# Another order of work inside an attention pair, and expert results scattered to token rows instead of gathered: a two-layer recurrent and mixture-of-experts kernel

## What was changed

Two parts. **Layer 0.** Each token's scattered row becomes 130 floats wide: behind the 128 features stand the two row numbers where its first- and second-choice result belong. `ys0_dram` is laid out by token (row 0 takes empty slots), so all of it is zeroed first (8 DMAs of 512 KB instead of one of 64 KB). After each unit POOL sends the two tiles of `slots0_y` to their tokens' rows by an indirect DMA each, the second after the first has landed; the row numbers are copied into one of two small buffers (`keep_ids`), and SP loads the next unit only after that. SP's 40 stores and POOL's 64 gathers go; at the end SP loads 8 groups of 4 tiles for each choice, 16 plain DMAs of 256 KB, and `sum_rows` waits by group. Scratch tensors of attention move into the end of the wider buffer. **Attention.** The transposed reciprocals move from the bank `ps_v` to the bank `ps_ctx`, and all three engines take another order.

```diff
-            sp.dma_start(ys0_dram[SLOTS0:, :], zeros[:, 0:P]).then_inc(zeroed0, 16)
+            for i in range(2 * NTOK // 1024):
+                sp.dma_start(ys0_dram[1 + i * 1024:1025 + i * 1024, :].rearrange("(p r) d -> p (r d)", p=P),
+                             zeros[:, 0:1024]).then_inc(rows_cleared, 16)
...
                 sp.wait_ge(x0_turned, g + 1)
+                sp.wait_ge(ids_kept, g + 1)
                 load_unit((g + 1) % (UNITS0 * E0))
-                sp.wait_ge(y0_out, g + 2)
-                sp.dma_start(ys0_dram[bass.ds(g * 256, 256), :].rearrange("(s p) d -> p s d", p=P),
-                             slots0_y[:, :, :]).then_inc(y0_stored, 16)
+            sp.wait_ge(y0_stored, 32 * UNITS0 * E0)
+            for g in range(NG):
+                for k, dst in enumerate((xn_tok, second)):
+                    row = 1 + k * NTOK + 512 * g
+                    if g:
+                        sp.wait_ge(gathered0[k], 16 * g)
+                    sp.dma_start(dst[:, 4 * g:4 * g + 4, :],
+                                 ys0_dram[row:row + 512, :].rearrange("(n p) d -> p n d", p=P)).then_inc(gathered0[k], 16)
...
-            for n in range(NT):
-                for k, dst in enumerate((xn_tok, second)):
-                    if n:
-                        pool.wait_ge(gathered0[k], 16 * n)
-                    nc.gpsimd.indirect_dma_start(dst[:, n, :], None, ys0_dram,
-                                                 bass.IndirectOffsetOnAxis(ap=slot_from[:, n, k:k + 1], axis=0)) \
-                        .then_inc(gathered0[k], 16)
+            def keep_ids(g):
+                pool.wait_ge(x0_in, 16 * (g + 1))
+                nc.gpsimd.tensor_copy(row_ids[:, g % 2, :, :], slots0_x[:, :, P:W0].bitcast(I32)).then_inc(ids_kept, 1)
+            keep_ids(0)
+            for g in range(UNITS0 * E0):
+                pool.wait_ge(y0_out, g + 2)
+                pool.wait_ge(ids_kept, g + 1)
+                for c in range(2):
+                    k = (g % UNITS0 * 2 + c) // (CAP0 // P)
+                    if c:
+                        pool.wait_ge(y0_stored, 32 * g + 16)
+                    nc.gpsimd.indirect_dma_start(ys0_dram, bass.IndirectOffsetOnAxis(ap=row_ids[:, g % 2, c, k:k + 1], axis=0),
+                                                 slots0_y[:, c, :], None).then_inc(y0_stored, 16)
+                    if c == 0 and g + 1 < UNITS0 * E0:
+                        keep_ids(g + 1)
+                pool.wait_ge(y0_stored, 32 * g + 32)
+                pool.sem_inc(rows_sent, 1)
```

ScalarE's order for pair `p`:

```diff
-                    if not early:
-                        rsums_out(p - 1, not (first and j == 1))
-                        probs_out(p - 1, 1, not (first and j == 1))
                     exps(p, j, 0, not early)
                     exps(p, j, 1, not early)
+                    if not early:
+                        rsums_out(p - 1, not (first and j == 1))
                     probs_out(p, 0, not early)
+                    probs_out(p, 1, not early)
```

TensorE's order for pair `p`:

```diff
                     both_scores(j)
-                    if not early:
-                        turn_rsums(p - 1, p + 1 + x)
-                        turn_probs(p * 2 - 1, p - 1, 1, not (first and j == 1))
                     if not (first and j < 2):
                         project(p - 2, (j - 2) % PAIRS, None if first else b)
-                    if not early:
-                        pe.wait_ge(rsumsT_ready, p)
                     v_mm_(b + (j + 1) // PAIRS, (j + 1) % PAIRS, p + 1, x)
                     if not early:
-                        values(p - 1, (j - 1) % PAIRS, x, not (first and j == 1))
-                    turn_probs(p * 2, p, 0, not early)
+                        values(p - 1, (j - 1) % PAIRS, not (first and j == 1))
+                        turn_rsums(p - 1)
+                    for a in range(2):
+                        turn_probs(p * 2 + a, p, a, not early)
                     qk_mm(b + (j + 2) // PAIRS, (j + 2) % PAIRS, p + 2, x)
```

VectorE's order for pair `p`:

```diff
+                    if not (first and j < 2):
+                        normalise(p - 2)
+                    values_out(p, j, x, not (first and j < 2))
                     for a in range(2):
                         dve.wait_ge(scores_done, p * 2 + a + 1)
...
                     side_work(b, j, x, (0, 1))
-                    if not early:
-                        normalise(p - 1)
-                    values_out(p + 1, (j + 1) % PAIRS, x, not early)
                     invert_sums(p, j)
                     side_work(b, j, x, (2, 3))
+                    spread_sums(p, not early)
```

More of the change, by code:

```diff
@@ L26 @@
 SLOTS0 = 2 * CAP0 * E0
+W0 = P + 2
 UNITS0 = 2 * CAP0 // 256
@@ L274, in build @@
         y0_stored = sem("y0_stored")
+        ids_kept = sem("row_ids_kept")
+        rows_cleared = sem("rows_cleared")
+        rows_sent = sem("rows_sent")
         up_ready = sem("up_ready")
@@ L708, in rsums_out @@
                     act.wait_ge(normed, p)
-                nc.scalar.copy(rsumsT[:, :], ps_v[:, T:2 * T]).then_inc(rsumsT_ready, 1)
+                nc.scalar.copy(rsumsT[:, :], ps_ctx[:, T:2 * T]).then_inc(rsumsT_ready, 1)
             def exps(p, j, a, waits):
@@ L807, in turn @@
                 for s in range(4):
-                    last = nc.tensor.transpose(ps_t[g % 2][:, 128 * s:128 * s + 128], xn_tok[:, 4 * g + s, :], ident)
+                    last = nc.tensor.transpose(ps_t[g % 2][:, 128 * s:128 * s + 128], (xn0, xn_tok)[layer][:, 4 * g + s, :], ident)
                 last.then_inc(turned, 1)
@@ L876, in turn_rows @@
                 for s in range(2):
-                    last = nc.tensor.transpose(ps_rows[:, P * s:P * s + P], slots0_x[:, s, :], ident)
+                    last = nc.tensor.transpose(ps_rows[:, P * s:P * s + P], slots0_x[:, s, 0:P], ident)
                 last.then_inc(x0_turned, 1)
@@ L1037, in turn_probs, with turn_rsums, values @@
                 last.then_inc(tr_done, 1)
-            def turn_rsums(p, last_v):
+            def turn_rsums(p):
                 pe.wait_ge(recip_done, p + 1)
-                pe.wait_ge(v_ready, last_v)
                 for i in range(2):
-                    last = nc.tensor.transpose(ps_v[:, T + P * i:T + P * i + P],
+                    last = nc.tensor.transpose(ps_ctx[:, T + P * i:T + P * i + P],
                                                rsums[:, i, :, :].rearrange("p a d -> p (a d)"), ident)
                 last.then_inc(rsums_turned, 1)
-            def values(p, j, x, waits):
+            def values(p, j, waits):
                 if waits:
@@ L1175, in attend_half @@
                     turn_slots(0, 0, 0)
-                values(p - 1, PAIRS - 1, x, True)
+                values(p - 1, PAIRS - 1, True)
+                turn_rsums(p - 1)
                 if x == 0:
@@ L1705, in attend @@
                     early = first and j == 0
+                    if not (first and j < 2):
+                        normalise(p - 2)
+                    values_out(p, j, x, not (first and j < 2))
+                    if j == 2 and not first:
+                        output_out(b - 1)
                     for a in range(2):
@@ L1713, in attend @@
                     side_work(b, j, x, (0, 1))
-                    if not early:
-                        normalise(p - 1)
-                    values_out(p + 1, (j + 1) % PAIRS, x, not early)
                     invert_sums(p, j)
                     side_work(b, j, x, (2, 3))
-                    if j == 1 and not first:
-                        output_out(b - 1)
+                    spread_sums(p, not early)
                     if x and not first and 3 <= j <= 5:
@@ L1741, in attend_half @@
                 p = (b0 + HB) * PAIRS
-                normalise(p - 1)
+                for k in (2, 1):
+                    normalise(p - k)
                 output_out(b0 + HB - 1)
```

91 lines of the change are left out of this document (44 added, 47 removed).

## The program it belongs to

```python
x = L0_attn_x                       # (16, 256, 128)
xn = layernorm(x)
s = scan(xn)                        # 256 steps: a state-space cell and a GRU cell, fused by a gate
g = silu(moe(xn, top-2 of 8 experts, capacity 1.25, hidden 512))
x = x + s * g
xn = layernorm(x)
s = attention(xn, 16 heads of 64)   # softmax over 256 keys in each sequence
g = silu(moe(xn, top-8 of 160 experts, hidden 64) + shared expert)
x = x + s * g
```

## Where the time went without the edit

| | us |
|---|---|
| median of 3 runs | 2101.28 |
| profiled execution, its own time | 2119.17 |
| its span | 2117.2 |
| TensorE matmul busy | 1783.0 (84%) |
| VectorE busy | 1207.5 (57%) |
| ScalarE busy | 976.5 (46%) |
| POOL busy | 665.3 (31%) |
| mean granted TensorE clock | 0.913 |

### Profiler output for the unedited kernel

One profiled execution on the slowest core, in us unless ns is written; L12 is line 12 of the kernel. 1 busy time (PEld: TensorE's weight loads), 2 busy tenths in 40 slices (PEclk: granted clock), 3 DMA queues, 4 the chain that ended last, 5 costly groups with the idle time before them and its releaser, 6 DMA issues.

```text
span 2117.2 us, 47615 instructions
## 1 busy us (share of the span) xinstructions
PE 1783.0 (84%) x13222; PEld 1482.7 (70%) x13309; DVE 1207.5 (57%) x4595; ACT 976.5 (46%) x3034; POOL 665.3 (31%) x679
## 2 busy tenths in 40 slices
PE   5889999999999379677888788899997787777877
PEld 2556799999997258546666666699995666565656
DVE  4543445555543136777666676666663666666666
ACT  2311244444442012436566666655552555555556
POOL 0034300000003610425555565500002455555552
PEclk9988899999998569869899999999998889999989
DMA  9600011111101100301111111176663111111111
GB/s 348 259 25 32 27 35 35 40 35 35 37 27 32 47 12 5 152 12 40 45 60 38 63 41 63 49 205 197 197 197 90 33 42 36 40 40 40 41 40 29
DMA packets 154510, 149.40 MB, mean 71 GB/s; under 512 B 17044, under 2 KB 134487, under 8 KB 154199
## 3 DMA queue, kind: packets, MB, share of 16 engines
q1 hardware_dynamic: 131828, 100.99, 14.8%
q0 software_dynamic: 21760, 46.18, 7.5%
q10 hardware_dynamic: 866, 1.58, 0.2%
HBM read 71.02 MB, written 77.66 MB: 70 GB/s over the span
## 4 chain that ended last, share of the span: by engine, by line
PE 70%; another core or an unknown queue 13%; DVE 7%; issue 5%; ACT 4%; DMA 1%; DVEq 0%; ACTq 0%
PE ps_y L838 7%; PE ps_t L1056 6%; PE ps_y L1035 5%; PE ps_rec L992 4%; PE ps_y L896 4%; PE ps_up L887 4%; PE ps_up L1121 4%; PE ps_up L1022 3%; PE ps_t L1138 3%; PE ps_rec L851 3%; PE ps_rec L1013 3%; PE ps_rec L853 3%; PE ps_t L856 3%; PE ps_t L854 3%
## 5 line engine op out<-in xcount | busy, mean ns | idle before, releaser
L543 POOL DMA_INDIRECT rows_g<-ys_dram,slot x256 | 251.7, 983 | 465.1 <-DMA ys_dram<-slots_y 239.4
L531 POOL DMA_INDIRECT xs_dram<-xn_tok,slot x256 | 248.0, 969 | 205.1 <-issue 95.2
L1708 DVE TENSOR_REDUCE negmax<-ps_up 128x2 f32<-128x512 f32 x256 | 166.0, 686 | 162.4 <-remote 108.6
L717 ACT ACTIVATE probs<-ps_up,negmax 128x256 f32<-128x256 f32 x512 | 236.7, 484 | 4.4 <-issue 2.6
L1337 DVE SCALAR_TENSOR_TENSOR mixn<-ps_rec,cols_sb,th_r 128x16 f32<-128x16 f32 x256 | 59.8, 234 | 287.2 <-ACT th_r L601 122.8
L694 ACT COPY probsT<-ps_y 128x512 f32<-128x512 f32 x256 | 150.3, 587 | 158.7 <-PE ps_y L1035 86.9
L838 PE MATMUL ps_y<-zeros 128*128 128x512 bf16 x660 | 212.8, 420 | 2.3 <-issue 0.9
L1013 PE MATMUL ps_rec<-aw,xb 128*128 128x128 f32 x520 | 97.7, 316 | 112.6 <-ACT rsumsT L709 85.3
L1056 PE MATMUL ps_t<-probsT,v_sb 128*64 128x256 f32 x1024 | 159.4, 435 | 38.4 <-issue 21.1
L1035 PE MATMUL ps_y<-misc,probs 128*128 128x128 f32 x1024 | 173.2, 295 | 4.1 <-ACT probs L717 4.1
L601 ACT ACTIVATE th_r<-ps_rec 128x16 f32<-128x16 f32 x256 | 46.2, 181 | 272.0 <-PE ps_rec L851 195.2
(11 more groups left out here) (250 smaller groups left out, 4474.5 us busy)
## 6 DMA issues: line engine op xcount, KB each, us to landing
xs_dram<-zeros SPq DMA_DIRECT2D x52, 512.0 KB, 5.2
xn_tok<-xs_dram SPq DMA_DIRECT2D x88, 256.0 KB, 2.8
ys_dram<-slots_y SPq DMA_DIRECT2D x84, 256.0 KB, 2.4
slots_x<-xs_dram SPq DMA_DIRECT2D x41, 128.0 KB, 2.1
ys_dram<-slots_y SPq DMA_DIRECT2D x40, 128.0 KB, 1.8
gate<-w_gate SPq DMA_DIRECT2D x1, 5120.0 KB, 15.9
down<-w_down SPq DMA_DIRECT2D x8, 640.0 KB
w_sb<-w POOLq DMA_DIRECT2D x16, 256.0 KB, 4.8
```

The lines of the kernel that those rows point to most:

```text
L531: nc.gpsimd.indirect_dma_start(xs_dram, bass.IndirectOffsetOnAxis(ap=slot[:, n, k:k + 1], axis=0), xn_tok[:, n, :], None).then_inc(scatter ...
L543: nc.gpsimd.indirect_dma_start(rows_g[:, i % 16, :], None, ys_dram, bass.IndirectOffsetOnAxis(ap=slot[:, i // TOPK1, i % TOPK1:i % TOPK1 + ...
L717: nc.scalar.activation(probs[:, a, i, :], ps_s[a][:, T * i:T * i + T], ACT.Exp, bias=negmax[:, a, i:i + 1], accum_out=sums[:, j % 4, i, a: ...
L1708: V.tensor_reduce(negmax[:, a, :], ps_s[a][:, :].rearrange("p (i t) -> p i t", i=2), AX_X, ALU.max, negate=True).then_inc(max_ready, 1)
```

## Measured

New time over old: 0.9526, so faster.

The changed kernel takes 2001.95 us (median of 4 runs, 1999.14 to 2005.45); the kernel before, beside it on the same chip, 2100.02 (4 runs, 2096.61 to 2101.77). The ratio is **0.9526**, 95% interval 0.9495 to 0.9556: 98 us less, where 122 were forecast. The two profiled executions lie further apart, 2119.17 and 1999.14 us, since that of before was 18 us above its median.

A forecast was written before the change was run, and what follows sets the result against it. Time that isn't work was seen at the end of the recurrence, where gathers run, and in attention, where TensorE's results come late. −78 + 20 − 64 = −122 us gave 1979 us on the median's scale, range 1905 to 2070.

The forecast's parts named there:

- Gathers out, plain loads in: End of the recurrence: 64 gathers go, steps return to 2.53 us, 78.3 us saved; the 16 loads cost nothing.
- The section of the Trainium skill: End of the recurrence: DMAs never contend with engines, so the loss isn't the gathers' and scatters cost nothing; 2037 us, chance 0.06.
- Scatters in the units: Layer 0's units: 80 indirect DMAs delay full TensorE's results by 0.25 us each, +20 us, bounds 0 and 98.
- the routing price: Steps 17 to 50: 33.8 us lost for 64 routing scatters with two in flight, 0.53 us each.
- The waits added in the unit: Units: SP's load behind POOL's copy and scatter, VectorE's wait for `rows_sent`; nothing, if a scatter lands within 4 us.
- Attention's order: Attention's pairs: 6.30 us for 6.85 in the first half, 7.05 for 7.50 in the second; −64 us.
- loop of 5.12 us: Attention pair, undisturbed: scores, row maxima, both heads' exponentials, second head's transposes, products, next scores; 5.34 at clock 0.91.
- the lateness of the scores stays: 0.96 and 1.71: Attention: VectorE's wait per pair before the row maxima, first and second half in us, taken as unchanged by the new order.
- attention's wait only moves: Attention: late results hold TensorE as a whole, four DMAs to a pair cost the same in any order; 2043 us, chance 0.20.
- The slower rival: Attention: second head's exponentials stand bare, 0.96 us in each of 128 pairs, +123, nothing gained; 2166 us, chance 0.11.
- The forecast's own range: Whole kernel: 1934 to 2035 us, with scatters at 0 to 0.53 each and attention ±30; the forecast has chance 0.45.
- the forecast −58: Layer 0: gathers gone, −78, and scatters in the units, +20, taken together.

## Review

### Why the prediction was right, and where it was not

The forecast was 1979 us with a range of 1905 to 2070; 2001.95 came. It lies 23 us above, well inside the range, but in part by luck, since two misses offset each other. By its steps:

- **Gathers out, plain loads in: right.** −78.3 was forecast, −81.2 came in the profiled pair; the other executions of the old layer 0 with the same gathers need 167.8 to 169.3 us for these steps, so against them it is some 73. The sixteen loads go out between these two, on SP's timeline of the changed kernel:

```profile
657.01 0.37 SPq L402 DMA_DIRECT2D xn_buf<-ys_dram  x1
...
679.11 0.36 SPq L402 DMA_DIRECT2D second<-ys_dram  x1
```

  The last leaves in step 227, as forecast, and every step up to 255 takes 2.25 to 2.76 us. That the loss was the gathers' is shown: with them one by one the steps pass at 2.49 us until rows are missing. The section of the Trainium skill that the prediction weighed ("SBUF — State Buffer", Who interferes with whom) would have left that loss in place; the measurement decides against its use here.
- **Scatters in the units: the reason right, the size wrong.** +20 was taken, 0.25 for each, with 0 as the lower end; the end came, 415.11 us for 415.15. The prediction had the argument, two scatters never in flight at once, and then took half the routing price all the same. The run with two in flight puts the price at 0.24 a scatter, and it is paid only there. The waits added in the unit cost nothing either, as forecast.
- **Attention's order: the term that failed.** −64 was forecast, −19 came by the timed run of attention alone (−28.6 in the profiled pair). Its loop of 5.12 us is right: 5.14 without gathers. Of the 64 us, 29 were forecast for the second half, where 20 and 24 came (446.1 to 426.3 and 459.0 to 435.0), with pairs of 7.08 us for a forecast 7.05. The other 35 were forecast for the first half, and no gain is to be seen there: pairs of 6.85 us for a forecast 6.30, and 411 to 426 us in six executions of the new order, 408 to 426 in five of the old. The failed step is "the lateness of the scores stays: 0.96 and 1.71". It did not stay: in the new order it is 1.42 and 1.89 us a pair. In the second half that is the excess of the pair: 5.14 + 1.89 − 0.16 (the idle time there without gathers, 8.7 / 54.5) = 6.87 of the 7.08 measured. In the first half 0.46 us more lateness takes most of the 0.55 us that a pair was to gain; 5.14 + 1.42 − 0.16 = 6.40 leaves 0.45 of the 6.85 unexplained. The new wait before the output projection may be part of that. No run has the first half without its scatters, so this stays open, and so does why the scores come later.
- **The rival "attention's wait only moves"** (0.20, 2043 us) was right for the first half; in the second the wait moved too, but 20 to 24 us went. The slower rival was not right: the second head's exponentials do stand bare, 0.70 and 1.21 us a pair before `turn_probs`, but what goes is as much.
- **The forecast's own range** is added up slightly wrong: scatters at 0 to 0.53 (−20 and +22 us) and attention ±30 around 1979 make 1929 to 2031, not 1934 to 2035. No reading hangs on it.
- **Not forecast:** steps 17 to 50, −8.4 in the profiled pair. Nine executions of the new layer 0 need 96.6 to 111.4 us for them, five of the old one 110.9 to 131.0, so the new layer 0 seems some 14 us better there, on average 104 for 119. Only the width of the scattered rows (520 bytes for 512) and what stands ahead of them differ. No run tells these apart; the cause is open.

On the scale of the medians, layer 0 gave −78 for the forecast −58, and attention −19 for −64: two errors of opposite sign, of which the second is the larger. The scatters that cost nothing made up for 20 of the 45 us that attention fell short; without that luck the miss would have been twice as wide.

### What to carry to other kernels

Look at how many indirect DMAs are in flight beside a full TensorE, before reordering the engines' work: the same rows, sent one at a time in the units, cost nothing, and one fewer in flight in attention gained twice what the whole new order did (tried on the new order only). When a wait is removed from a loop that late results hold, ask which other loop the same lateness runs through; the wait that is gone is not the gain. Measure the undisturbed pair (here by leaving the gathers out) before crediting an order: the old one was the faster one without disturbance.

### What the runs showed of the hardware

How late TensorE's results reach other engines depended on the number of indirect DMAs in flight: one, no delay in the units or at the end; two, 0.72 us more between a matmul and its consumer in the unit shown, and 13 us in the step of the earlier trace rows; three gathers for two in attention, 40 us in all. It was not that POOL was at work: with the end's gathers one by one it started nine of them beside twelve steps of 2.49 us.

It is no single threshold. In attention's first half POOL's scatters also go two at a time (line 530 of the kernel before), and there the scores are late: 51.3 of the 76.9 us before the row maxima are "remote" in the changed kernel. Two gathers in flight in the second half leave 8.7 us and nothing "remote". Whether scatters and gathers differ or VectorE's wait for rows covers the rest, no run separates; nor does any show by what path the results are held up.

Where results came late, the granted clock fell as well, and that lasted longer than the gathers. Stages of the kernel before:

```profile
720.00:740.00 20.00, 2.83 (x8) 0.74 (x6) 0.49 (x3) 0.18 (x1) 13.72 (x15) 0.50 0.18 49
...
760.00:780.00 20.00, 19.78 (x75) 14.39 (x75) 7.58 (x45) 1.94 (x12) 0.00 (x0) 0.50 0.00 0
780.00:800.00 20.00, 19.87 (x141) 15.79 (x142) 12.65 (x73) 4.45 (x23) 0.00 (x0) 0.96 0.00 0
```

From 720 to 740 us TensorE works 2.83 of 20 us, at 0.50. From 760 to 780 no gather runs and it is busy for 19.78, but still at 0.50, the 1.2 GHz level, and gets through 75 matmuls where 141 follow in the next 20 us at 0.96. Right behind the last gather stand steps 228 to 233; the last operations of steps 227 and 233:

```profile
757.20 0.19 DVE L1352 SCALAR_TENSOR_TENSOR hist_g<-zg,newn 128x16 f32 x1
...
783.35 0.19 DVE L1352 SCALAR_TENSOR_TENSOR hist_g<-zg,newn 128x16 f32 x1
```

They take 26.15 us where 6 × 2.53 = 15.2 would do. So some 11 of the 78.3 us, by this estimate, are the slow stretch after the last gather.
